# Expert tiles of a mixture-of-experts layer: TensorE turns the products, the DMA queue turns only the rows, and the down-projection follows one tile behind

## The chip, the cores and the metric

The kernel runs on one core of one Trainium2 chip. The metric is the device time of one execution in microseconds (us). A core has five engines that run their own instruction streams and meet through semaphores: TensorE (PE in the profile; its weight loads are PEld), VectorE (DVE), ScalarE (ACT), GpSimd (POOL) and SyncE (SP), which here only issues transfers. Sixteen DMA engines move data. A name with a q (SPq, POOLq, PEldq) is the instruction queue or sequencer of that engine.

## The reference

The input is 8 batches of 256 rows of 512 numbers. Four blocks follow one another, each on a layer norm of its input and each added to it: attention over a context, a gated feed-forward, a retention-like mixer, and a mixture of experts. Only the last one is touched:

```python
logits = einsum('th,eh->te', x, gate_w)          # T = 2048 rows, E = 8 experts
topk_w, topk_idx = top_k(softmax(logits), 2)     # two experts for each row
cw = zeros((T, 8)).at[arange(T)[:, None], topk_idx].add(topk_w / topk_w.sum(-1))
for e in range(8):
    g, u = split(x @ w1[e], 2)                   # 512 -> 352 and 352
    moe += cw[:, e] * (silu(g) * u @ w2[e])      # 352 -> 512
out = x + moe + shared(x)
```

## The kernel before

The kernel works the four blocks off in order. In the last one the shared expert is computed densely (`shared_up`, `shared_down`). For the eight experts, GpSimd has scattered every normalised row twice, once for each chosen expert, into a DRAM buffer `sorted_x`, where each expert's rows begin at a multiple of 128. That makes 39 tiles (`SLOTS`) of 128 rows, each with one expert. A row is stored as two float16 parts, high and low, so that three float16 products make up one float32 product. The hidden products are split in the same way.

A tile i goes through these steps, each on its engine:

- SP transposes the tile's rows from DRAM into `xgT` with a transposing transfer (`turn_rows`, L451). There are three buffers, and the transfer for tile i waits until TensorE has used tile i-3.
- TensorE multiplies them with the expert's gate and up weights in 24 matmuls of 352 columns (`tile_up`, L944 and L945), into one of two pairs of banks.
- ACT makes `tg = silu(gate)` (`tile_silu`, L1181), DVE `th = tg * up` (`tile_product`, L1690), ACT the high part of `th` (`tile_part_hi`, L1187), DVE the low part (`tile_part_lo`, L1695). The 352 columns are padded to 384.
- SP transposes both parts with a second transposing transfer, from `th_parts` to `thT` (`turn_hidden`, L457). It needs the low part. SP's queue alternates between the two kinds of transfer, hidden tile i and then rows of tile i+3.
- TensorE multiplies `thT` with the down weights in 9 matmuls of 512 columns into bank 4 (`tile_down`, L955). In TensorE's order this is two tiles behind: up(i), down(i-2), up(i+1), down(i-1).
- ACT scales bank 4 by the row's weight into one of three buffers `ty` (`tile_y`, L1192; the profile calls it `xn`, whose memory it takes). This waits until GpSimd has let a buffer go.
- GpSimd adds the 128 rows to the output in DRAM with an indirect transfer that accumulates (L596). Each waits until the one before has landed, since two tiles may hold the same row.

Which expert a tile has is known only at run time. TensorE's sequencer reads it from memory into a register (`value_load`, L961), and addresses the weights with it. The tiles run in a loop of 12 tiles a lap (`pe.Fori`, L976); each lap begins with three such reads. `experts` holds the split weights of all experts; those of experts 2 to 7 are loaded by ACT's queue at the start of tiles 0, 1, 4, 7, 10 and 13 (`load_expert`, L1174), each waiting for the load before, 2.2 MB each. `hold` is a semaphore wait of the sequencer that is an instruction of its own.

Of the kernel before, what the change touches and what calls it, by code (L numbers as in the profile page):

```python
# [5 lines left out]
def build_decoder_pair(nc, x_in, ctx_in, mask_in, l0_gate, l0_up, l0_down, l0_gscale, l0_uscale, l0_dscale,  # L6
                       wh_in, wg_in, wo_in, gamma_in, beta_in, router_in, w1_in, w2_in, sw1_in, sw2_in, sw3_in,
                       decay_in, out):
    F32, F16 = mybir.dt.float32, mybir.dt.float16
# [3 lines left out]
    P = 128  # L13
# [30 lines left out]
    with ctx_stack as top:  # L44
        def sb(scope, name, shape, dt):
            return scope.enter_context(nc.sbuf_tensor(name, shape, dt))
# [11 lines left out]
        def done(s, n):  # L58
            return n + 1 + next(free for t, free in free_at_start.values() if t is s)
# [154 lines left out]
        thT = sb(moe, "thT", [P, 2, 6, P], F16)  # L214
# [3 lines left out]
        th_parts = sb(moe, "th_parts", [P, 2, 2, 3 * P], F16)  # L218
# [58 lines left out]
        h_turned = [loads[6 + i] for i in range(2)]  # L277
# [6 lines left out]

        def h_turns(i):
            return 32 + 16 * (i // 2) + 16
# [69 lines left out]
        def _(sp):  # L356
# [96 lines left out]
            def turn_hidden(i):  # L453
                sp.wait_ge(t_tlo, done(t_tlo, i))
                if i >= 2:
                    sp.wait_ge(t_y, i - 1)
                sp.dma_start_transpose(thT[:, i % 2], th_parts[:, i % 2].rearrange("p s c -> p (s c)")).then_inc(h_turned[i % 2], 16)  # L457

# [8 lines left out]
            for i in range(SLOTS):  # L467
                turn_hidden(i)
                if i + XR < SLOTS:
                    turn_rows(i + XR)  # L470
# [132 lines left out]
        def _(pe):  # L603
# [345 lines left out]
            def tile_down(i, expert, half, turns):  # L949
                pe.wait_ge(h_turned[half], turns)  # L950
                hold(pe, t_ycopy, room(t_ycopy, i))
                block = experts[:, EXPERTS - 1 - expert, :].rearrange("p (k s u) -> p k s u", k=KC, s=2)
                for c in range(3):
                    for n, (part, w) in enumerate(((0, 0), (0, 1), (1, 0))):
                        last = pe.matmul(bank[4][:], thT[:, half, part * 3 + c, :],  # L955
                                         block[:, :, w, 2 * HID + c * P:2 * HID + (c + 1) * P],
                                         start=(c == 0 and n == 0), stop=(c == 2 and n == 2))
                last.then_inc(t_y, 1)
# [15 lines left out]
            tile_up(1, loaded_expert(1), 1, x_turns(1), 1)  # L974
            LAPS = (SLOTS - 2) // LAP
            with pe.Fori(0, LAPS) as lap:  # L976
                older, old = expert_of(lap * LAP), expert_of(lap * LAP + 1)
                expert = loaded_expert(lap * LAP + 2)
                for s in range(LAP):
                    i = lap * LAP + (s + 2)  # L980
                    tile_up(i, expert, (s + 2) % XR, lap * (16 * LAP // XR) + x_turns(s + 2), s % 2)
# [5 lines left out]
            older, old, expert = expert_of(rest), expert_of(rest + 1), loaded_expert(rest + 2)  # L987
            for i in range(rest + 2, SLOTS):
# [3 lines left out]
                tile_down(i - 2, older, i % 2, h_turns(i - 2))  # L992
                older, old, expert = old, expert, next_expert
            tile_down(SLOTS - 2, older, SLOTS % 2, h_turns(SLOTS - 2))
            tile_down(SLOTS - 1, old, (SLOTS - 1) % 2, h_turns(SLOTS - 1))


        @block.scalar
        def _(act):
# [205 lines left out]
            tile_part_hi(0)  # L1205
            for i in range(1, SLOTS):
# [3 lines left out]
            tile_y(SLOTS - 2)  # L1210
# [4 lines left out]
        def _(dve):  # L1215
# [477 lines left out]
            def tile_part_lo(i):  # L1693
                dve.wait_ge(t_thi, i + 1)
                dve.tensor_tensor(th_parts[:, i % 2, 1, :], th[:], th_parts[:, i % 2, 0, :], ALU.subtract).then_inc(t_tlo, 1)  # L1695

            dve.wait_ge(filled, 4)
            for i in range(SLOTS):
                tile_product(i)
                tile_part_lo(i)  # L1700

# [40 lines left out]
```

## Time and profile before

| what | value |
|---|---|
| median of 3 runs | 1017.35 us (1013.89 to 1021.64) |
| profiled execution | 1020.03 us |
| its span, first to last instruction | 1018.3 us |
| mean granted TensorE clock | 0.947 |
| TensorE matmuls busy | 879.3 us, 86% of the span |
| DVE, ACT, POOL busy | 495.8, 294.7 and 216.7 us |
| expert tiles, from the first L944 to the end | about 749.5 to 1018.3 us |

The span is one profiled execution, and the time of that execution is 1.7 us longer than its span; it lies 2.7 us above the median of the runs. Times in the rows are us from the start of the span. The duration of a matmul in a row runs from its start to its end, and matmuls overlap, so the distance between starts tells TensorE's pace.

### The profile page before, as it was taken

What the parts mean: (1) busy time and instruction counts of PE and PEld (TensorE: products, weight loads), DVE (VectorE), ACT (ScalarE), POOL (GpSimd) and SP (SyncE); (2) the same over time, 40 slices, a digit from 0 to 9 for tenths busy, and PEclk for the clock granted to TensorE, in tenths of its full rate; (3) what the DMA queues carried; (4) which work ended last, traced back from release to release, by engine and by line L of the source; (5) the groups of instructions that cost most, each with busy time, mean ns of one, the idle gap of its engine ahead of it and who ended that gap; (6) DMA issues with size and microseconds to landing.
All of it is one profiled execution on the core that took longest, in us unless ns stands there. A gap on an engine that the chain in (4) does not pass through costs nothing. (4 is left out here: it accounts for less than half of the span.)

```text
span 1018.3 us, 14823 instructions
## 1 busy us (share of the span) xinstructions
PE 879.3 (86%) x4527; PEld 475.7 (47%) x4528; DVE 495.8 (49%) x887; ACT 294.7 (29%) x485; POOL 216.7 (21%) x207
## 2 busy tenths in 40 slices
PE   0898777899999999879969998799998989989980
PEld 0666433344444434445545554554444545555540
DVE  3489778657677566542137888643221111111110
ACT  0322221234444444422402333321102222222320
POOL 1222044300000000000025553026201112232222
PEclk9999898999999999979989999599998999999996
DMA  8612123236555564192020111734759999987763
GB/s 287 158 31 62 31 63 93 91 105 201 181 187 191 184 200 139 30 352 85 0 86 21 41 41 42 280 144 186 199 193 263 196 231 159 129 129 120 122 102 42
DMA packets 148456, 137.39 MB, mean 135 GB/s; under 512 B 85240, under 2 KB 109816, under 8 KB 148416
## 3 DMA queue, kind: packets, MB, share of 16 engines
q1 hardware_dynamic: 137072, 104.86, 36.5%
q0 software_dynamic: 8176, 18.65, 10.0%
q10 hardware_dynamic: 3168, 13.37, 3.8%
q8 instruction: 23, 0.38, 0.1%
q14 instruction: 17, 0.14, 0.0%
HBM read 63.84 MB, written 55.12 MB: 117 GB/s over the span
## 5 line engine op out<-in xcount | busy, mean ns | idle before, releaser
L689 PE MATMUL bank<-xT_hi,wq 128*128 (+1 forms) x384 | 146.9, 383 | 6.6 <-DVE xT_lo L1370 3.8
L689 PE MATMUL bank<-xT_lo,wq 128*128 (+1 forms) x384 | 146.6, 382 | 0.0
L944 PE MATMUL bank<-experts,xgT 128*128 x468 | 142.1, 316 | 3.8 <-issue 3.8
L945 PE MATMUL bank<-experts,xgT 128*128 x468 | 141.9, 316 | 0.0
L596 POOL DMA_INDIRECT out<-xn,tail x39 | 61.1, 1566 | 228.8 <-DMA out<-xn,tail 166.4
L955 PE MATMUL bank<-experts,thT 128*128 x351 | 87.1, 396 | 18.1 <-DMA thT<-th_parts 10.8
L1690 DVE SCALAR_TENSOR_TENSOR th<-bank,tg 128x352 f32<-128x352 f32 x39 | 20.5, 525 | 168.3 <-ACT tg L1181 168.2
L710 PE MATMUL bank<-wq,fT_hi 128*128 128x512 f16 x192 | 75.0, 391 | 17.4 <-DVE fT_lo L1383 12.9
L710 PE MATMUL bank<-wq,fT_lo 128*128 128x512 f16 x192 | 75.0, 390 | 0.0
L491 POOL TENSOR_SCALAR vareps<-meanvar 128x2 f32<-128x2 f32 (+1 forms) x16 | 6.1, 379 | 311.6 <-DVE meanvar L1305 236.5
L689 PEld LDWEIGHTS bank<-xT_hi,wq 128*128 128x128 f16 x384 | 38.0, 99 | 53.6 <-DVE xT_lo L1370 3.9
L955 PEld LDWEIGHTS bank<-experts,thT 128*128 128x128 f16 x351 | 35.2, 101 | 59.3 <-issue 27.2
L944 PEld LDWEIGHTS bank<-experts,xgT 128*128 128x128 f16 x468 | 46.3, 99 | 32.7 <-issue 6.6
L1378 DVE SCALAR_TENSOR_TENSOR fused<-bank,uscale,silu 128x512 f32<-128x512 f32 x48 | 35.8, 747 | 49.6 <-issue 28.3
L900 PE MATMUL bank<-xT_hi,sw_split 128*128 128x512 f16 (+1 forms) x192 | 59.8, 391 | 0.0
L945 PEld LDWEIGHTS bank<-experts,xgT 128*128 128x128 f16 x468 | 46.4, 99 | 27.3 <-issue 0.6
L689 PEld LDWEIGHTS bank<-xT_lo,wq 128*128 128x128 f16 x384 | 37.9, 99 | 44.5 <-issue 1.6
L1062 ACT ACTIVATE fT_hi<-fused 128x512 f16<-128x512 f32 x48 | 30.2, 630 | 90.9 <-DVE fused L1378 90.9
L1383 DVE TENSOR_TENSOR fT_lo<-fused,fT_hi 128x512 f16<-128x512 f32 x48 | 39.1, 814 | 32.4 <-ACT fT_hi L1062 32.4
L1192 ACT ACTIVATE xn<-bank,tail 128x512 f32<-128x512 f32 x39 | 26.8, 687 | 71.8 <-POOLq L595 56.2
L1181 ACT ACTIVATE tg<-bank 128x352 f32<-128x352 f32 x39 | 18.1, 463 | 100.1 <-PE bank L945 93.0
L1363 DVE SCALAR_TENSOR_TENSOR unit_split<-unit_f,unit_split 128x1088 f16<-128x1088 f32 x32 | 41.0, 1283 | 9.7 <-ACT unit_split L1044 9.7
(223 smaller groups left out, 1542.4 us busy)
## 6 DMA issues: line engine op xcount, KB each, us to landing
split_w<-unit_split SPq DMA_DIRECT2D x32, 544.0 KB, 3.1
experts<-split_w ACTq DMA_DIRECT2D x6, 2176.0 KB, 9.7
unit_f<-in_L_ffn_w SPq DMA_DIRECT2D x32, 352.0 KB, 3.7
sorted_x<-pad_row SPq DMA_DIRECT2D x3, 3341.0 KB, 25.5
experts<-split_w SPq DMA_DIRECT2D x2, 2176.0 KB, 19.6
x_res<-in_x SPq DMA_DIRECT2D x8, 512.0 KB, 9.0
ctx_nat<-in_ctx SPq DMA_DIRECT2D x8, 512.0 KB, 10.1
unit_f<-in_L_ffn_w SPq DMA_DIRECT2D x32, 128.0 KB, 3.5
```

The costliest lines, as they stand in the source:

```text
L596: pool.indirect_dma_start(out, bass.IndirectOffsetOnAxis(tail[:, i, 0:1], 0), ty[:, i % YR, :], None, compute_op=ALU.add,).then_inc(t_y_ad ...
L689: last = pe.matmul(bank[at][:], wq[:, c, (t * KC + k) * P:(t * KC + k + 1) * P], part[:, k, bass.ds(g * GW, GW)], start=(k == 0 and part i ...
L710: last = pe.matmul(bank[4 + i][:], part[:, c % FR, i * P:(i + 1) * P], wq[:, c, 2 * DIM:QW], start=(c == 0 and part is fT_hi), stop=(c == ...
L900: last = pe.matmul(bank[at][0:rows, :], w1_part(w, k, t * HID + c * P, rows), part[:, k, m * GW:(m + 1) * GW], start=(k == 0 and i == 0), ...
L944: pe.matmul(bank[2 * half][:, 0:HID], rows, experts[:, EXPERTS - 1 - expert, at:at + HID], start=first, stop=end)
L945: last = pe.matmul(bank[2 * half + 1][:, 0:HID], rows, experts[:, EXPERTS - 1 - expert, at + HID:at + 2 * HID], start=first, stop=end)
L955: last = pe.matmul(bank[4][:], thT[:, half, part * 3 + c, :], block[:, :, w, 2 * HID + c * P:2 * HID + (c + 1) * P], start=(c == 0 and n = ...
L1062: act.activation(fT_hi[:, c % FR, :], fused[:, c % 2, :], ACT.Copy).then_inc(b_fhi, 1)
L1192: act.activation(ty[:, i % YR, :], bank[4][:], ACT.Copy, scale=tail[:, i, 1:2].bitcast(F32)).then_inc(t_ycopy, 1)
L1363: dve.scalar_tensor_tensor(unit_split[:, slot, 1, :], unit_f32[:, slot, :], WS, unit_split[:, slot, 0, :], ALU.mult, ALU.subtract).then_in ...
L1378: dve.scalar_tensor_tensor(fused[:, c % 2, :], bank[2 + slot][:], uscale[:, c:c + 1], silu[:, slot, :], ALU.mult, ALU.mult).then_inc(b_fus ...
L1383: dve.tensor_tensor(fT_lo[:, c % FR, :], fused[:, c % 2, :], fT_hi[:, c % FR, :], ALU.subtract).then_inc(b_flo, 1)
```

## The change

The second transposing transfer goes. Instead TensorE transposes the two parts of the hidden products itself: six matmuls of 128 columns with the identity as the moving operand, high and low part added up in bank 5 (`tile_hidden`, which calls `transpose_parts`, a function that is used elsewhere in the kernel already). ACT then makes the high part of the transposed product from bank 5 (`tile_h_hi`), and DVE the low part (`tile_h_lo`). `th_parts`, `thT_hi` and `thT_lo` have one buffer each. TensorE's order becomes up(i), down(i-1), hidden(i), and each lap begins with two reads of an expert's number where there were three. On SP only the transposing transfers of the rows are left.

```diff
-            def turn_hidden(i):
-                sp.wait_ge(t_tlo, done(t_tlo, i))
-                if i >= 2:
-                    sp.wait_ge(t_y, i - 1)
-                sp.dma_start_transpose(thT[:, i % 2], th_parts[:, i % 2].rearrange("p s c -> p (s c)")).then_inc(h_turned[i % 2], 16)
...
-            for i in range(SLOTS):
-                turn_hidden(i)
-                if i + XR < SLOTS:
-                    turn_rows(i + XR)
+            for i in range(XR, SLOTS):
+                turn_rows(i)
...
+            def tile_hidden(i):
+                pe.wait_ge(t_tlo, done(t_tlo, i))
+                pe.wait_ge(t_hlo, room(t_hlo, i))
+                for c in range(3):
+                    last = transpose_parts(bank[5][:, c * P:(c + 1) * P], th_parts, c)
+                last.then_inc(t_hT, 1)
+
+            def tile_down(i, expert):
+                pe.wait_ge(t_hlo, done(t_hlo, i))
                 hold(pe, t_ycopy, room(t_ycopy, i))
...
-            tile_up(1, loaded_expert(1), 1, x_turns(1), 1)
-            LAPS = (SLOTS - 2) // LAP
+            tile_hidden(0)
+            LAPS = (SLOTS - 1) // LAP
             with pe.Fori(0, LAPS) as lap:
-                older, old = expert_of(lap * LAP), expert_of(lap * LAP + 1)
-                expert = loaded_expert(lap * LAP + 2)
+                old = expert_of(lap * LAP)
+                expert = loaded_expert(lap * LAP + 1)
                 for s in range(LAP):
...
-                    tile_down(lap * LAP + s, older, s % 2, lap * (16 * LAP // 2) + h_turns(s))
-                    older, old, expert = old, expert, next_expert
+                    tile_down(lap * LAP + s, old)
+                    tile_hidden(i)
+                    old, expert = expert, next_expert
...
             def tile_part_hi(i):
                 act.wait_ge(t_h, done(t_h, i))
-                if i >= 2:
-                    act.wait_ge(h_turned[i % 2], h_turns(i - 2))
-                act.activation(th_parts[:, i % 2, 0, :], th[:], ACT.Copy).then_inc(t_thi, 1)
+                act.wait_ge(t_hT, room(t_hT, i))
+                act.activation(th_parts[:, 0, :], th[:], ACT.Copy).then_inc(t_thi, 1)
+
+            def tile_h_hi(i):
+                act.wait_ge(t_hT, done(t_hT, i))
+                act.activation(thT_hi[:].rearrange("p k c -> p (k c)"), bank[5][:, 0:3 * P], ACT.Copy).then_inc(t_hhi, 1)
...
                 tile_silu(i)
                 tile_part_hi(i)
-                if i >= 2:
-                    tile_y(i - 2)
+                tile_y(i - 1)
+                tile_h_hi(i)
...
+            def tile_h_lo(i):
+                dve.wait_ge(t_hhi, i + 1)
+                dve.tensor_tensor(thT_lo[:].rearrange("p k c -> p (k c)"), bank[5][:, 0:3 * P],
+                                  thT_hi[:].rearrange("p k c -> p (k c)"), ALU.subtract).then_inc(t_hlo, 1)
```

TensorE, the end of a lap of the loop and the start of the next, before. L955 is `tile_down`, L976 the loop's branch, L961 the read of an expert's number, L944 and L945 `tile_up`, and ISA stands for the sequencer's register instructions and waits:

```order
L955 MATMUL bank4<-experts,thT 128x512
L955 ISA
L955 MATMUL bank4<-experts,thT 128x512 x2
L976 REGISTER_ALU
L976 COMPARE_AND_BRANCH
L961 TENSOR_LOAD tile_expert_i
L961 ISA x2
L961 TENSOR_LOAD tile_expert_i
L961 ISA x2
L961 TENSOR_LOAD tile_expert_i
L961 ISA x2
L327 ISA
```

The same place in the changed kernel, whose line numbers are others: L952 is `tile_down`, L599 `transpose_parts`, L973 the branch, L958 the read, L934 `tile_up`:

```order
L952 MATMUL bank4<-experts,thT_hi 128x512
L952 MATMUL bank4<-experts,thT_lo 128x512
L940 REGISTER_ALU
L599 MATMUL bank5<-ident16,th_parts 128x128 [waits t_hlo,t_tlo]
L599 MATMUL bank5<-ident16,th_parts 128x128 x5
L973 REGISTER_ALU
L973 COMPARE_AND_BRANCH
L958 TENSOR_LOAD tile_expert_i
L958 ISA x2
L958 TENSOR_LOAD tile_expert_i
L958 ISA x2
L325 ISA
```

Six transposes with a wait for the low part (`t_tlo`) now stand between the down-projection and whatever comes next, the branch here and `tile_up` inside a lap; one read of an expert's number is gone from the lap's start.

ScalarE, the last three tiles before. L1181 is `tile_silu`, L1187 `tile_part_hi`, L1192 `tile_y`:

```order
L1181 ACTIVATE tg<-bank0 128x352 [waits t_h,t_gu]
L1187 ACTIVATE th_parts<-th 128x384 [waits loads6,t_h]
L1192 ACTIVATE xn<-bank4,tail 128x512 [waits t_y_left,t_y]
L1181 ACTIVATE tg<-bank2 128x352 [waits t_h,t_gu]
L1187 ACTIVATE th_parts<-th 128x384 [waits loads7,t_h]
```

The same in the changed kernel, where L1188 is `tile_h_hi`:

```order
L1179 ACTIVATE tg<-bank2 128x352 [waits t_h,t_gu]
L1184 ACTIVATE th_parts<-th 128x384 [waits t_hT,t_h]
L1193 ACTIVATE xn<-bank4,tail 128x512 [waits t_y_left,t_y]
L1188 ACTIVATE thT_hi<-bank5 128x384 [waits t_hT]
L1179 ACTIVATE tg<-bank0 128x352 [waits t_h,t_gu]
L1184 ACTIVATE th_parts<-th 128x384 [waits t_hT,t_h]
```

The new copy stands behind `tile_y`, and so behind GpSimd's release of a buffer (`t_y_left`); the wait for the transposing transfer (`loads6`, `loads7`) is one for TensorE's transposes (`t_hT`).

## Rows read from the trace of the kernel before

**Rows 1.** Costliest groups on the page, the down-projection: busy, mean ns, idle before, releaser

```profile
L955 PE MATMUL bank<-experts,thT 128*128 x351 | 87.1, 396 | 18.1 <-DMA thT<-th_parts 10.8
```

**Rows 2.** Two stretches: length, busy of each engine, PEclk, DMA share, GB/s

```profile
880.00:920.00 40.00, 37.32 (x211) 21.10 (x210) 7.02 (x13) 10.97 (x21) 11.69 (x8) 0.96 0.83 122
920.00:960.00 40.00, 40.00 (x241) 23.34 (x239) 8.21 (x15) 12.70 (x23) 10.98 (x8) 1.00 0.81 126
```

**Rows 3.** Timeline, GpSimd's accumulating transfers and one ScalarE copy: start, duration, idle before

```profile
776.58 0.69 ACT L1192 ACTIVATE xn<-bank,tail 128x512 f32<-128x512 f32 x1 [3.96 <-PE bank L955]
778.10 1.59 POOL L596 DMA_INDIRECT out<-xn,tail  x1 [9.60 <-ACT xn L1192]
...
863.32 1.55 POOL L596 DMA_INDIRECT out<-xn,tail  x1 [4.14 <-DMA out<-xn,tail]
...
1005.31 1.56 POOL L596 DMA_INDIRECT out<-xn,tail  x1 [4.04 <-DMA out<-xn,tail]
1010.60 1.55 POOL L596 DMA_INDIRECT out<-xn,tail  x1 [3.73 <-issue]
```

**Rows 4.** Waits from 740 us on: total us, times, longest

```profile
POOL out L596 <- DMA out<-xn,tail: 166.4, 35, 9.6
...
ACT xn L1192 <- POOLq L595: 56.2, 20, 5.5
```

**Rows 5.** Timeline of one tile, from TensorE's first matmul to the low part

```profile
882.67 0.31 PE L944 MATMUL bank<-experts,xgT 128*128 x1
...
886.25 2.11 PE L955 MATMUL bank<-experts,thT 128*128 x9
886.45 0.46 ACT L1181 ACTIVATE tg<-bank 128x352 f32<-128x352 f32 x1 [0.61 <-PE bank L945]
886.94 0.52 DVE L1690 SCALAR_TENSOR_TENSOR th<-bank,tg 128x352 f32<-128x352 f32 x1 [3.85 <-ACT tg L1181]
887.50 0.52 ACT L1187 ACTIVATE th_parts<-th 128x384 f16<-128x384 f32 x1 [0.59 <-DVE th L1690]
...
888.06 0.56 DVE L1695 TENSOR_TENSOR th_parts<-th,th_parts 128x384 f16<-128x384 f32 x1 [0.59 <-ACT th_parts L1187]
```

**Rows 6.** Timeline, `transpose_parts` (L609) in the third block, what stood behind and ahead of it

```profile
551.14 0.61 PE L609 MATMUL bank<-ident,row_parts 128*128 128x128 f16 x8
...
551.59 0.38 PE L801 MATMUL bank<-wgo_hi,xT_hi 128*128 128x512 f16 x1
...
635.83 0.69 DVE L1515 TENSOR_TENSOR row_parts<-xn,row_parts 128x512 f16<-128x512 f32 x1 [0.57 <-ACT row_parts L1122]
...
636.57 0.62 PE L609 MATMUL bank<-ident,row_parts 128*128 128x128 f16 x8 [3.69 <-DVE row_parts L1515]
```

**Rows 7.** Around the loop's branch at 909 us: TensorE's timeline, then its sequencer (min/median/max ns, first to last start)

```profile
908.58 2.11 PE L955 MATMUL bank<-experts,thT 128*128 x9
...
913.34 0.32 PE L944 MATMUL bank<-experts,xgT 128*128 x1 [2.64 <-issue]
...
918.61 2.10 PE L955 MATMUL bank<-experts,thT 128*128 x9
...
L976 PEldq COMPARE_BRANCH  x1: 207/207/207, 909.3 to 909.3; - x1
...
L961 PEldq TENSOR_LOAD <-tile_expert_i x3: 300/309/897, 909.7 to 911.8; - x3
...
L328 PEldq EVENT_SEMAPHORE  x3: 51/51/2625, 905.8 to 913.0; - x3
```

**Rows 8.** Timeline, the low part of tile 0, and tile 1 from its silu on

```profile
755.02 0.56 DVE L1695 TENSOR_TENSOR th_parts<-th,th_parts 128x384 f16<-128x384 f32 x1 [0.65 <-ACT th_parts L1187]
...
762.14 0.46 ACT L1181 ACTIVATE tg<-bank 128x352 f32<-128x352 f32 x1 [7.15 <-DMA experts<-split_w]
...
763.75 0.56 DVE L1695 TENSOR_TENSOR th_parts<-th,th_parts 128x384 f16<-128x384 f32 x1 [0.59 <-ACT th_parts L1187]
```

**Rows 9.** DMA queues from 786 to 794 us, behind an expert's load: packets, MB, share

```profile
q1 hardware_dynamic: 3928, 0.97, 93.2%
```

More of the change, by code:

```diff
@@ L213, in build_decoder_pair @@
         xgT = sb(moe, "xgT", [P, XR, 2 * KC, P], F16)
-        thT = sb(moe, "thT", [P, 2, 6, P], F16)
+        thT_hi = sb(moe, "thT_hi", [P, 3, P], F16)
+        thT_lo = sb(moe, "thT_lo", [P, 3, P], F16)
         tail = sb(moe, "tail", [P, SLOTS, 2], U32)
@@ L217, in build_decoder_pair @@
         th = sb(moe, "th", [P, 3 * P], F32)
-        th_parts = sb(moe, "th_parts", [P, 2, 2, 3 * P], F16)
+        th_parts = sb(moe, "th_parts", [P, 2, 3 * P], F16)
         ty = xn
@@ L276, in build_decoder_pair @@
         tail_loaded = loads[5]
-        h_turned = [loads[6 + i] for i in range(2)]
         d_weighted = sem("d_weighted")
@@ L283, in x_turns @@
             return 32 + 16 * (i // XR) + 16
-        def h_turns(i):
-            return 32 + 16 * (i // 2) + 16
+        t_hT, t_hhi, t_hlo = sem("t_hT", 1), sem("t_hhi"), sem("t_hlo", 1)
         t_y, t_ycopy = sem("t_y"), sem("t_ycopy", 1)
@@ L947, in tile_up @@
                 last.then_inc(t_gu, 1)
-            def tile_down(i, expert, half, turns):
-                pe.wait_ge(h_turned[half], turns)
+            def tile_hidden(i):
[6 more added lines that the diff above has]
+                pe.wait_ge(t_hlo, done(t_hlo, i))
                 hold(pe, t_ycopy, room(t_ycopy, i))
@@ L953, in tile_down @@
                 for c in range(3):
-                    for n, (part, w) in enumerate(((0, 0), (0, 1), (1, 0))):
-                        last = pe.matmul(bank[4][:], thT[:, half, part * 3 + c, :],
+                    for n, (part, w) in enumerate(((thT_hi, 0), (thT_hi, 1), (thT_lo, 0))):
+                        last = pe.matmul(bank[4][:], part[:, c, :],
                                          block[:, :, w, 2 * HID + c * P:2 * HID + (c + 1) * P],
@@ L973, in _ @@
             pe.wait_ge(d_acc, done(d_acc, TILES - 1))
-            tile_up(1, loaded_expert(1), 1, x_turns(1), 1)
-            LAPS = (SLOTS - 2) // LAP
+            tile_hidden(0)
+            LAPS = (SLOTS - 1) // LAP
             with pe.Fori(0, LAPS) as lap:
-                older, old = expert_of(lap * LAP), expert_of(lap * LAP + 1)
-                expert = loaded_expert(lap * LAP + 2)
+                old = expert_of(lap * LAP)
+                expert = loaded_expert(lap * LAP + 1)
                 for s in range(LAP):
-                    i = lap * LAP + (s + 2)
-                    tile_up(i, expert, (s + 2) % XR, lap * (16 * LAP // XR) + x_turns(s + 2), s % 2)
+                    i = lap * LAP + (s + 1)
+                    tile_up(i, expert, (s + 1) % XR, lap * (16 * LAP // XR) + x_turns(s + 1), (s + 1) % 2)
                     if s < LAP - 1:
                         next_expert = loaded_expert(i + 1)
-                    tile_down(lap * LAP + s, older, s % 2, lap * (16 * LAP // 2) + h_turns(s))
-                    older, old, expert = old, expert, next_expert
+                    tile_down(lap * LAP + s, old)
+                    tile_hidden(i)
+                    old, expert = expert, next_expert
             rest = LAPS * LAP
-            older, old, expert = expert_of(rest), expert_of(rest + 1), loaded_expert(rest + 2)
-            for i in range(rest + 2, SLOTS):
+            old, expert = expert_of(rest), loaded_expert(rest + 1)
+            for i in range(rest + 1, SLOTS):
                 tile_up(i, expert, i % XR, x_turns(i), i % 2)
@@ L991, in _ @@
                     next_expert = loaded_expert(i + 1)
[L992 to L995, printed above, removed]
+                tile_down(i - 1, old)
+                tile_hidden(i)
+                old, expert = expert, next_expert
+            tile_down(SLOTS - 1, old)
         @block.scalar
@@ L1205, in _ @@
             tile_part_hi(0)
+            tile_h_hi(0)
             for i in range(1, SLOTS):
@@ L1209, in _ @@
                 tile_steps(i)
-            tile_y(SLOTS - 2)
             tile_y(SLOTS - 1)
@@ L1694, in tile_part_lo @@
                 dve.wait_ge(t_thi, i + 1)
-                dve.tensor_tensor(th_parts[:, i % 2, 1, :], th[:], th_parts[:, i % 2, 0, :], ALU.subtract).then_inc(t_tlo, 1)
+                dve.tensor_tensor(th_parts[:, 1, :], th[:], th_parts[:, 0, :], ALU.subtract).then_inc(t_tlo, 1)
+            def tile_h_lo(i):
+                dve.wait_ge(t_hhi, i + 1)
+                dve.tensor_tensor(thT_lo[:].rearrange("p k c -> p (k c)"), bank[5][:, 0:3 * P],
+                                  thT_hi[:].rearrange("p k c -> p (k c)"), ALU.subtract).then_inc(t_hlo, 1)
             dve.wait_ge(filled, 4)
@@ L1700, in _ @@
                 tile_part_lo(i)
+                tile_h_lo(i)
 INPUTS = ["x", "ctx_2048", "mask_BxS2_bk0", "L0_ffn_gate_w", "L0_ffn_up_w", "L0_ffn_down_w", "L0_ffn_gate_scale",
```

## The prediction, made before the change was run

> **What bounds the kernel now.** I read the stretches of the expert tiles first. From 920 to 960 us TensorE is busy all 40 us [rows 2], so it looks like the bound. The timeline of GpSimd's accumulating transfers says otherwise [rows 3]. From the one at 778.10 us to the last at 1010.60 there are 37 periods in 232.5 us, 6.28 us each, and the waits show that this is a chain: GpSimd waited 35 times for its own transfer to land, 166.4 us in total, and ScalarE 20 times, 56.2 us, for GpSimd to free a `ty` buffer [rows 4]. For the transposed hidden products TensorE waited only 10.8 us in all [rows 1]. The chain's floor is the 5.29 us from 1005.31 to 1010.60, with TensorE already done. Before 863.32 it is slower: 11 periods from 778.10 take 85.2 us, 7.7 each, around the loads of the experts, behind which the transposing transfers pile up (3928 packets, 93.2% of 8 us, [rows 9]). TensorE's own tile takes 5.6 us with its short pauses (four tiles in the 22.3 us from its down group at 886.25 to that at 908.58, [rows 5, 7]). So two chains lie side by side, GpSimd's slightly in front.
>
> **What the change takes away.** 39 transposing transfers, TensorE's 10.8 us of waiting for them, and their share of the pile-up: 6 of the 14 blocks that a tile transposes. All of this lies beside GpSimd's chain or loosens it. It is worth something only if TensorE's chain stays shorter.
>
> **What it adds for each tile.** So far TensorE ran the down-projection of an older tile and the next tile's up-projection while ACT and DVE made `th`. Now hidden(i) stands between them and waits for the low part of the same tile, so up(i+1) can't start before it. That closes a loop through four engines, and its length is read from one tile [rows 5]. From TensorE's first matmul (882.67) to silu (886.45) are 3.78 us, and from there to the end of the low part (888.06 + 0.56 = 888.62) 2.17 us: together 5.95. down(i-1) lies inside the 2.17 us (9 matmuls, 2.11 us from 886.25), which leaves a pause of some 0.3 us. Then come the pickup and the six transposes. After the low part of the rows ended at 636.52, the first transpose began at 636.57, 0.05 us later [rows 6]; eight of them took 0.45 us to the next matmul's start (551.14 to 551.59), so six take 0.34. That gives 5.95 + 0.05 + 0.34 = **6.34 us** as the lower bound. The sequencer may make it longer: it stands in the wait, has nothing prepared, and must put out twelve instructions of hidden(i), then waits, registers and the first up matmul. After the branch it took 0.34 us from its last wait, at 913.0, to the first matmul at 913.34 [rows 7]. With an estimated 0.35 to 0.4 us for the twelve before (as long as TensorE itself needs for them) this is 0.75 instead of 0.39 us after the release, and **6.70 us** is the upper bound. No row shows such a pickup whole, so I take 6.5, between the two. Nothing can be gained here: four steps that ran beside TensorE now stand in its loop.
>
> The Trainium skill (TensorE: Matmul & The Clock Gate, section Back-to-back issue gap) gives about 81 ns for a matmul of 128 columns in a stream with its weight loads, which by an estimate from that page makes 0.49 us of the six; [rows 6] show 56 ns. By the page the sum would come out 36 x 0.15 = 5.4 us longer.
>
> The two new copies, `tile_h_hi` and `tile_h_lo`, cost about 0.55 and 0.6 us (the same shape as `tile_part_hi` and the low part, [rows 5]), but have until down(i), a whole up(i+1) later. They are covered by its 3.6 us. `tile_h_hi` stands behind `tile_y` on ACT, which is done before the transposes are (down(i-1) ends 1.9 us after silu begins, and the copy takes 0.69 us; the transposes end at about 2.7), unless GpSimd holds the buffers. On SP, rows no longer wait behind hidden tiles; that is free.
>
> **The lap's edge.** The read of experts' numbers is slow. In the sequencer's rows the branch stands at 909.3 us, three reads follow, and the next matmul comes at 913.34 after a pause of 2.64 us [rows 7]: about 1.1 us a read, 0.3 for the branch. Until now the sequencer is mostly ahead, and only this edge showed. Now it leaves the wait of hidden(i) with nothing ahead, so two reads and a branch are exposed each time, 2.4 us, at tiles 13, 25 and 37: 7.2 us. The ends are 1.5 us (both reads as fast as the fastest load of 0.30 us and as much again for registers) and 3.2 us (one load as slow as the 0.90 us in the row, and the pickup late). Also the clock: after that pause the 24 matmuls of tile 26 took from 913.34 to 918.61, 5.27 us, where those of tile 21 took 3.58 [rows 5, 7]. The granted clock of that stretch is 0.96, that of the next 1.00 [rows 2], so a part of them ran at 1.2 GHz instead of 2.4. I count 1.7 us at two of the three edges: 3.4 us.
>
> **The start.** Tile 1's silu waits until the load of an expert is done, 762.14, and its low part ends at 764.31 [rows 8]. The old order had put up(2) ahead of that. Now hidden(1) must follow 764.31, and up(2) starts at 764.8 at the earliest. Pauses of over 2 us before and behind hidden(0), whose low part ends at 755.58 [rows 8], may leave up(1) at the low clock, which makes it up to 768. I take 766.
>
> **The end.** After the first matmul of up(38): low part 5.95, transposes 0.55, `tile_h_hi` 0.57, `tile_h_lo` 0.6, down 0.05 + 2.11, `tile_y` 0.03 + 0.69, GpSimd's pickup 0.83 (776.58 + 0.69 to 778.10, [rows 3]), and 7.7 from the last transfer's start to the end of the span: 19.1 us.
>
> **Sum.** 766.0 + 36 x 6.5 + 7.2 + 3.4 + 19.1 = **1029.7 us** of span, against 1018.3: 11.4 us more. The profiled execution took 1020.03, which gives 1031.4; against the median of 1017.35 it is **1028.8, say 1029**. The bounds: 764.8 + 36 x 6.34 + 3 x 1.5 + 0 + 19.1 = 1016.6 (less 1.7), and 768 + 36 x 6.7 + 3 x 3.2 + 3 x 1.7 + 19.1 = 1043.0 (24.7 more), so 1016 to 1042 beside the median.
>
> **Rivals.**
> 1. GpSimd's chain keeps the end, and the change makes it shorter. For it speaks that this chain is in front today, and that the pile-up behind each load loses 6 of 14 blocks: 0.43 x 7.5 us = 3.2 us at each of four loads [rows 9], 13 us in all, giving 1004. Against it: the last accumulating transfer would have to start by 997.6, so TensorE's tile may take no more than (997.6 - 766 - 10.6 - 11.4) / 36 = 5.8 us, and [rows 5] already have 5.95 before the transposes. Chance 0.08.
> 2. GpSimd's chain and TensorE's add up. While the experts load, GpSimd stays as slow as now, at 7.7 us, and reaches its transfer 12 at 863 us; TensorE alone would bring it there at 848. The three `ty` buffers cover about two periods, 11 us. Beyond these `tile_y` waits and holds up `tile_h_hi` behind it, which it can't do today. That costs 4 us, up to 15 if the clock falls at each wait: 1033 to 1044. It decides from a lag of 11 us on. Chance 0.12.
> 3. The clock falls often. Each tile now has a short pause of TensorE. Today pauses of 0.3 us or less leave the clock full, and it fell behind 2.64 us [rows 7]. If every second tile ran its up-projection at 1.2 GHz in part, 18 x 1.7 = 31 us come on top: 1060. Chance 0.07. The Trainium skill (TensorE: Matmul & The Clock Gate, section A second HAM failure mode: psum-queue depth-cycling) tells of a kernel whose short pauses between groups of matmuls made the clock swing. By that rule this rival would be the outcome; no stretch of this trace with pauses that short shows it.
>
> **Chances.** Forecast 0.73, rivals 0.08, 0.12, 0.07. A change of 1% is 10.2 us, about what a measurement of this kernel can tell from none. The forecast has its middle just above that line and reaches from -2 to +25, so it gives 0.40 for slower by over 1% and 0.33 for within. With rivals 2 and 3 slower is 0.58, with rival 1 faster is 0.08, the rest 0.34. The range holds the forecast's bounds and rival 2: 1014 to 1044.
>
> **What would show it.** Right: `tile_up` starting every 6.3 to 6.7 us, each transposing group of TensorE released by DVE's low part; GpSimd released by ScalarE's copy and no longer by its own transfer in the second half; pauses of 2 us and more before tiles 13, 25 and 37. Wrong: a tile under 6.2 us, GpSimd still released by its transfer at the end, or up(2) starting well before 764 us.

## The result, and the profile after

The changed kernel takes 1027.46 us, the median of 6 runs (1025.01 to 1029.56), where the kernel before now stands at 1017.65 (6 runs). The ratio is 1.0103, with a 95% interval of 1.0074 to 1.0131: about 1% slower, as forecast (1029). The profiled execution took 1025.20 us, with a span of 1023.3.

The two profiled executions differ ahead of the expert tiles already. The first `tile_up` matmul stands at 744.47 us after and at 749.51 before, while nothing was changed there, so that much is from execution to execution. From there to the end of the span it is 278.8 us after and 268.8 before: 10.0 us more, in line with the medians. Where I compare traces below I count from that first matmul.

The timeline of one tile, in the middle of the stage, has the loop that the prediction drew (start, duration, engine, idle time before and its releaser):

```profile
880.45 0.46 ACT L1179 ACTIVATE tg<-bank 128x352 f32<-128x352 f32 x1 [3.13 <-PE bank L935]
880.94 0.53 DVE L1691 SCALAR_TENSOR_TENSOR th<-bank,tg 128x352 f32<-128x352 f32 x1 [3.03 <-ACT tg L1179]
881.50 0.52 ACT L1184 ACTIVATE th_parts<-th 128x384 f16<-128x384 f32 x1 [0.59 <-DVE th L1691]
882.05 0.56 DVE L1696 TENSOR_TENSOR th_parts<-th,th_parts 128x384 f16<-128x384 f32 x1 [0.59 <-ACT th_parts L1184]
882.39 0.69 ACT L1193 ACTIVATE xn<-bank,tail 128x512 f32<-128x512 f32 x1 [0.37 <-PE bank L952]
882.67 0.51 PE L599 MATMUL bank<-ident,th_parts 128*128 128x128 f16 x6 [0.32 <-DVE th_parts L1696]
883.04 0.32 PE L934 MATMUL bank<-experts,xgT 128*128 x1
883.22 0.49 ACT L1188 ACTIVATE thT_hi<-bank 128x384 f16<-128x384 f32 x1
...
883.74 0.56 DVE L1700 TENSOR_TENSOR thT_lo<-bank,thT_hi 128x384 f16<-128x384 f32 x1 [1.13 <-ACT thT_hi L1188]
...
886.83 0.46 ACT L1179 ACTIVATE tg<-bank 128x352 f32<-128x352 f32 x1 [3.13 <-PE bank L935]
```

TensorE's transposes start 0.06 us after DVE's low part, and the next tile's first matmul 0.37 us after them. From one silu to the next are 6.38 us, where the tiles around that of [rows 5] followed one another every 5.5.

The waits from 740 us on (total us, times, longest) show the exchange against [rows 4]: GpSimd is now released 16 times by ScalarE's copy, twice before, and ScalarE's copy waits for TensorE, no longer for GpSimd. TensorE waits for DVE's low part at 38 tiles:

```profile
POOL out L586 <- ACT xn L1193: 119.4, 16, 46.1
POOL out L586 <- DMA out<-xn,tail: 110.5, 21, 10.7
...
PEld bank L599 <- DVE th_parts L1696: 30.8, 38, 0.8
...
ACT xn L1193 <- PE bank L952: 17.0, 39, 3.0
PE bank L599 <- DVE th_parts L1696: 12.1, 38, 0.3
```

GpSimd's transfers, answering to [rows 3], show the handover. At 868.92 it still waits for its own transfer, and it goes on doing so until 918.17, though its periods are 6.2 to 6.5 us from 886.45 on. From 924.79 on ScalarE's copy releases it, and its period is TensorE's 6.4:

```profile
868.92 1.56 POOL L586 DMA_INDIRECT out<-xn,tail  x1 [4.13 <-DMA out<-xn,tail]
...
924.79 1.55 POOL L586 DMA_INDIRECT out<-xn,tail  x1 [5.06 <-ACT xn L1193]
...
1010.03 1.56 POOL L586 DMA_INDIRECT out<-xn,tail  x1 [4.83 <-ACT xn L1193]
1015.62 1.55 POOL L586 DMA_INDIRECT out<-xn,tail  x1 [4.03 <-DMA out<-xn,tail]
```

The edges of the loop, in TensorE's timeline at tiles 13, 25 and 37, all three now with a pause ([rows 7] had one of that size):

```profile
836.43 0.32 PE L934 MATMUL bank<-experts,xgT 128*128 x1 [2.87 <-issue]
...
917.55 0.32 PE L934 MATMUL bank<-experts,xgT 128*128 x1 [2.24 <-issue]
...
996.40 0.32 PE L934 MATMUL bank<-experts,xgT 128*128 x1 [1.66 <-issue]
```

And TensorE's clock behind the first two of them, and in tile 1 (stretch, busy times, PEclk, DMA share, GB/s):

```profile
836.40:841.70 5.30, 5.26 (x24) 3.04 (x25) 0.00 (x0) 0.00 (x0) 1.55 (x1) 0.68 0.98 339
917.50:921.20 3.70, 3.65 (x25) 2.48 (x26) 0.00 (x0) 0.00 (x0) 1.56 (x1) 1.00 0.33 24
752.00:760.00 8.00, 6.68 (x26) 3.67 (x27) 0.24 (x1) 0.12 (x1) 0.00 (x0) 0.57 0.80 257
```

After the pause of 2.87 us the next up-projection ran mostly at 1.2 GHz and took 5.3 us; after that of 2.24 it stayed at 2.4 GHz and took 3.6.

### The profile page after: what moved, and what is told of

It reads as the page before. It is cut to its first block and busy times, and to the rows that moved or that the text cites. A ratio compares the mean times of both kernels' runs of the same rounds, so it can differ in the third digit from the quotient of the medians.

```text
span 1023.3 us, 15301 instructions
## 1 busy us (share of the span) xinstructions
PE 890.8 (87%) x4761; PEld 483.5 (47%) x4762; DVE 516.4 (50%) x926; ACT 314.0 (31%) x524; POOL 216.4 (21%) x207
## 5 line engine op out<-in xcount | busy, mean ns | idle before, releaser
L934 PE MATMUL bank<-experts,xgT 128*128 x468 | 143.7, 320 | 9.0 <-issue 9.0
L935 PE MATMUL bank<-experts,xgT 128*128 x468 | 143.3, 319 | 0.0
L1691 DVE SCALAR_TENSOR_TENSOR th<-bank,tg 128x352 f32<-128x352 f32 x39 | 20.5, 525 | 134.1 <-ACT tg L1179 134.1
L952 PE MATMUL bank<-experts,thT_hi 128*128 x234 | 69.7, 379 | 1.4 <-DVE thT_lo L1700 1.4
L934 PEld LDWEIGHTS bank<-experts,xgT 128*128 128x128 f16 x468 | 46.4, 99 | 33.0 <-issue 10.0
L1047 ACT ACTIVATE silu<-bank,gscale 128x512 f32<-128x512 f32 x48 | 32.9, 685 | 42.3 <-PE bank L679 41.8
L952 PE MATMUL bank<-experts,thT_lo 128*128 x117 | 44.4, 379 | 0.0
## 6 DMA issues: line engine op xcount, KB each, us to landing
x_res<-in_x SPq DMA_DIRECT2D x8, 512.0 KB, 10.1
ctx_nat<-in_ctx SPq DMA_DIRECT2D x8, 512.0 KB, 10.6
```

The costliest lines, as they stand in the source:

```text
L934: pe.matmul(bank[2 * half][:, 0:HID], rows, experts[:, EXPERTS - 1 - expert, at:at + HID], start=first, stop=end)
L935: last = pe.matmul(bank[2 * half + 1][:, 0:HID], rows, experts[:, EXPERTS - 1 - expert, at + HID:at + 2 * HID], start=first, stop=end)
L952: last = pe.matmul(bank[4][:], part[:, c, :], block[:, :, w, 2 * HID + c * P:2 * HID + (c + 1) * P], start=(c == 0 and n == 0), stop=(c == ...
L1691: dve.scalar_tensor_tensor(th[:, 0:HID], bank[2 * (i % 2) + 1][:, 0:HID], 1.0 / WS, tg[:], ALU.mult, ALU.mult).then_inc(t_h, 1)
```

## The experiments

All ratios are against the kernel before on the same chip. The runs used several chips, on which the kernel before had medians from 1014.4 to 1018.0 us, so runs are compared by their ratios, and a difference of 2 or 3 us between the medians of two rows says nothing. "Two behind" is short for TensorE's order up(i), hidden(i-1), down(i-2).

| run | ratio | 95% interval | median us |
|---|---|---|---|
| the change | 1.0103 | 1.0074 to 1.0131 | 1027.46 |
| two behind | 1.0029 | 1.0004 to 1.0054 | 1017.29 |
| change, loop written out | 1.0052 | 1.0026 to 1.0078 | 1019.03 |
| change, no low part | 0.9962 | 0.9932 to 0.9992 | 1011.85 |
| before, half the adds | 0.9779 | 0.9737 to 0.9821 | 993.17 |
| change, half the adds | 1.0093 | 1.0058 to 1.0127 | 1025.94 |
| two behind, half the adds | 0.9822 | 0.9761 to 0.9883 | 998.15 |
| before, down one behind | 1.0128 | 1.0058 to 1.0198 | 1030.31 |
| two behind, no row transposes | 0.9889 | 0.9819 to 0.9959 | 1004.00 |
| two behind, written out, early start | 1.0002 | 0.9956 to 1.0047 | 1016.03 |
| two behind, rows issued mid-up | 0.9996 | 0.9960 to 1.0032 | 1017.29 |
| the same on the early start | 1.0017 | 0.9982 to 1.0052 | 1018.15 |
| two behind, written out, rows mid-up late | 1.0025 | 0.9996 to 1.0054 | 1018.50 |

### Which chain holds which kernel

GpSimd's chain is loosened by leaving out every second accumulating transfer, in three kernels.

```diff
                 if i:
-                    pool.wait_ge(t_y_added, 16 * i)
+                    pool.wait_ge(t_y_added, 16 * ((i + 1) // 2))
                     pool.sem_inc(t_y_left, 1)
+                if i % 2:
+                    continue
                 pool.indirect_dma_start(
```

> The kernel before, with the accumulating transfer of every odd tile left out, so that half of the tiles' results are missing from the output. Nothing else changes. If GpSimd's chain of transfers is what bounds the kernel before (theory A), its end falls back to TensorE's: the last up-projection some 5 to 10 us earlier because GpSimd no longer holds buffers, and the last transfer right behind its copy instead of 11 us later, so 998 to 1007 us. If TensorE bounds it (theory B), only the tail of a few us goes, 1012 to 1017.

> The changed kernel with the accumulating transfer of every odd tile left out, as in the run on the kernel before, which fell to 993 us; half of the tiles' results are missing from the output. Theory 1 (in the changed kernel TensorE's loop through ACT and DVE sets the end, GpSimd's chain has slack): nearly nothing happens, 1022 to 1027; at most the last transfer no longer waits for the one before it. Theory 3 (GpSimd's chain still holds it in the load phase): 5 us or more less.

The kernel before fell by 2.2% to 993 us, more than theory A gave; the changed one hardly moved against the change's own 1.0103. In the trace of the kernel before with half the adds GpSimd is never released by its own transfer any more, and TensorE runs its tiles at 5.5 us:

```profile
POOL out L598 <- ACT xn L1194: 232.6, 20, 44.7
```

So GpSimd's chain held the kernel before, with some 20 us of slack in TensorE's chain beneath it, and TensorE's chain holds the changed one. The 20 us are an upper figure: the experiment also takes half of that traffic off the DMA engines, and what share of the gain (2.2%, some 22 us) comes from that is not separated.

### The loop through four engines, or the transposes themselves

```diff
-                dve.tensor_tensor(th_parts[:, 1, :], th[:], th_parts[:, 0, :], ALU.subtract).then_inc(t_tlo, 1)
+                dve.sem_inc(t_tlo, 1)
...
-                    last = transpose_parts(bank[5][:, c * P:(c + 1) * P], th_parts, c)
+                    last = pe.matmul(bank[5][:, c * P:(c + 1) * P], th_parts[:, 0, c * P:(c + 1) * P], ident16[:], start=True, stop=True)
```

> The changed kernel without the low part of the hidden products before the transposes: DVE's subtraction (0.56 us) and three of the six transposing matmuls are left out, which makes the result coarser; DVE only signals. Theory 1 (loop through the engines): the loop is shorter by 0.56 + 0.03 + 3 x 0.056 = 0.76 us a tile, 6.43 to about 5.7, 36 x 0.76 = 27 us, and GpSimd's chain (5.3 to 5.6 us a tile and more around the loads) may take over near that: 1001 to 1010. Theory 2 (the matmuls' own time): 38 x 3 x 0.056 = 6 us less, 1021.

It came to 1011.85 us, 1.4% under the change, far beyond the 6 us that the three matmuls are worth and 2 us above theory 1's range. The tile fell from 6.38 to 5.84 us, not to 5.7: between the down group and the next tile's matmuls TensorE no longer waits at all, so its own work is the bound, and GpSimd is released by its own transfer 34 times. The timeline of TensorE has the down-projection's last pair at 873.65, the three transposes right behind it, and the next down group at 878.20:

```profile
873.65 0.59 PE L952 MATMUL bank<-experts,thT_hi 128*128 x2
874.09 0.38 PE L952 MATMUL bank<-experts,thT_lo 128*128 x1
874.30 0.33 PE L943 MATMUL bank<-ident,th_parts 128*128 128x128 f16 x3
878.20 0.59 PE L952 MATMUL bank<-experts,thT_hi 128*128 x2
```

The other way to open the loop keeps all work and moves the transposes one tile later:

```diff
+            tile_up(1, loaded_expert(1), 1, x_turns(1), 1)
-            tile_hidden(0)
+            tile_hidden(0, 0)
...
-                    tile_down(lap * LAP + s, old)
-                    tile_hidden(i)
+                    tile_hidden(lap * LAP + (s + 1), (s + 1) % 2)
+                    tile_down(lap * LAP + s, older, s % 2)
```

with two buffers each for `th_parts`, `thT_hi` and `thT_lo`.

> TensorE still transposes the hidden products, but one tile later: its order is up(i), hidden(i-1), down(i-2), with two buffers for the parts and for the transposed parts, as the kernel before had them. Theory 1 (the loop through the engines costs, not the transposes): TensorE no longer waits for the low part of the same tile, a tile costs it 3.58 + 0.34 + 1.92 = 5.84 us instead of the 6.43 measured, 33 x 0.6 = 20 us less than the changed kernel, and then GpSimd's chain of transfers, relieved of the hidden transposes, is close behind: 1004 to 1012 us. Theory 2 (the six matmuls and two more copies cost by themselves, by occupying the engines): about as the changed kernel, 1022 to 1028. Theory 3 (GpSimd's chain of accumulating transfers holds the end in every version): about 1015 to 1020, with GpSimd released by its own transfer to the end.

1017.29 us, ratio 1.0029 against 1.0103: some seven tenths of the loss are gone with all six matmuls and both copies still there. Theory 1 holds for what the change costs. What it forecast for this version is wrong, though: theory 3's range came true for it, no gain over the kernel before, though not its claim that GpSimd's chain holds every version. TensorE's tile is 5.85 us, and GpSimd's chain holds the end again (waits of that kernel):

```profile
POOL out L586 <- DMA out<-xn,tail: 163.3, 34, 10.5
...
ACT xn L1196 <- POOLq L585: 62.0, 17, 7.2
```

> The version with TensorE's transposes two tiles behind, which gave 1017, with the accumulating transfer of every odd tile left out (half of the results are missing). Its trace shows TensorE's tile at 5.86 us and GpSimd released by its own transfer 34 times. If GpSimd's chain holds that version, it falls as the kernel before did, to 996 to 1004 us, some 3 to 8 above the 993 of the kernel before with half the adds, since a tile costs TensorE 0.34 us more. If TensorE holds it, it stays at 1012 or above.

It fell to 998.15 us, ratio 0.9822, and settles that. By the ratios it stands 4 us above the kernel before with half the adds, where 36 x 0.34 = 12 us were to be expected for the six transposes. The traces show the rest. From the silu of tile 2 to that of tile 38 the kernel before with half the adds took 12.2 us more than 36 tiles of 5.52, mostly beside the experts' loads, where TensorE waited 10.1 us for transposed products; this version took only 5.7 us more than 36 tiles of 5.86, and nothing there waits for a hidden transpose in the queue.

### The edges of the loop

The loop is written out on TensorE, the tiles in Python's `for`:

```diff
-            LAPS = (SLOTS - 1) // LAP
-            with pe.Fori(0, LAPS) as lap:
...
+            LAPS = 0
```

> The changed kernel with the loop of 12 tiles a lap written out on TensorE, so that no branch and no double read of experts' numbers is left; one read for each tile, between up and down, stays. In the profile of the changed kernel the three edges (tiles 13, 25, 37) cost 4.7 + 2.4 + 1.8 = 8.9 us over an ordinary tile. Theory 1 (the edges are exposed because the sequencer stands in the wait of the transposes): 7 to 9 us less, 1018 to 1021. Rival (the pauses come from elsewhere, such as instruction loading, which a longer program makes more of): no less than 1025.

1019.03 us, ratio 1.0052 against 1.0103: 5 us by the ratios, and 7.5 by the stage in the two traces (271.3 against 278.8). The 8.4 between the medians compare two chips. The pauses of 2.87, 2.24 and 1.66 us are gone, and tiles run at 6.4 throughout but for two behind the experts' loads (8.0 and 8.8 us). The expected 7 to 9 us lies within what the runs can tell, at the upper end of it.

That it is the wait that exposes the edges was not tried by an edit of its own, but two traces bear on it. In two behind with half the adds, where TensorE waits for nothing in the middle of the stage, the three tiles behind an edge took 0.9, 1.3 and 0.8 us over the ordinary 5.86; in the change with half the adds, where it waits in every tile, 4.1, 2.4 and 1.8 us over 6.38.

### The other half of the change alone

The kernel before with both transposing transfers, but with up(i), down(i-1) on TensorE and `tile_y(i - 1)` on ACT:

```diff
-                    tile_down(lap * LAP + s, older, s % 2, lap * (16 * LAP // 2) + h_turns(s))
+                    tile_down(lap * LAP + s, old, s % 2, lap * (16 * LAP // 2) + h_turns(s))
```

> One part of the change alone: the kernel before, with both transposing transfers kept, but TensorE's down-projection one tile behind instead of two. TensorE then needs the transposed products of tile i-1 right after up(i). From the low part's end to the landed transfer are some 3.5 us in quiet stretches and up to 10 around an expert's load. Theory 1 (what counts is the way from up(i) to what TensorE next needs of it): TensorE waits about 0.5 us at each quiet tile and several us at each load, and the clock falls with it: 1030 to 1050, slower than the changed kernel. Rival (the transposed products are there in time anyway): 1015 to 1020.

1030.31 us, ratio 1.0128. The time was as forecast at the lower end, the place of the waits half wrong: a quiet tile has no wait (5.5 us), since the transposed products are there in time, but the tiles next to an expert's load take 14 to 16.5 us. TensorE's waits in that kernel, beside 10.8 us in [rows 1]:

```profile
PE bank L955 <- DMA thT<-th_parts: 41.8, 12, 9.0
```

So with the transposing transfers kept, one tile behind would have been no better. What the second tile of distance covered was the loads.

### Why GpSimd's chain did not become faster without the hidden transposes

From 860 to 910 us the DMA queues carry much less in the version two behind. Packets, MB and share, first of the kernel before, then of that version:

```profile
q1 hardware_dynamic: 16704, 4.13, 51.1%
```

```profile
q1 hardware_dynamic: 8935, 2.22, 23.7%
```

Still GpSimd's periods there are 5.7 to 6.2 us, against 5.4 to 5.9 before. In that version the row transpose is issued at the end of up(i), which falls on GpSimd's start:

```profile
871.41 1.55 POOL L586 DMA_INDIRECT out<-xn,tail  x1 [4.48 <-DMA out<-xn,tail]
871.58 0.46 ACT L1182 ACTIVATE tg<-bank 128x352 f32<-128x352 f32 x1
...
877.38 1.56 POOL L586 DMA_INDIRECT out<-xn,tail  x1 [4.42 <-DMA out<-xn,tail]
877.43 0.46 ACT L1182 ACTIVATE tg<-bank 128x352 f32<-128x352 f32 x1
```

> The version two tiles behind without the row transposes of tiles 3 to 38: every tile from the fourth on reads rows that an earlier tile left in the buffer, so most results are wrong, and no transposing transfer runs beside GpSimd's accumulating ones. The question is why GpSimd's chain did not become faster when the hidden transposes went: its periods were 6.0 to 6.1 us from 843 to 908 us, where the kernel before had 5.5 to 5.8 with twice the transposes. Theory P (the transfer of the rows, which in that version is issued just when GpSimd starts its own, slows it): periods between the loads and the end fall to 5.3 us as far as GpSimd is released by its transfer, TensorE's 5.86 us takes over, 998 to 1004 us. Theory Q (the transfer itself takes that long, whatever else runs): periods stay near 6, 1012 to 1017.

The edit drops `turn_rows` for tiles 3 to 38 and the waits for them:

```diff
-            for i in range(XR, SLOTS):
-                turn_rows(i)
```

1004 us, and GpSimd's periods fall to 5.4 to 5.6 in that stretch, still held by its own transfer:

```profile
866.01 1.56 POOL L584 DMA_INDIRECT out<-xn,tail  x1 [3.88 <-DMA out<-xn,tail]
871.50 1.55 POOL L584 DMA_INDIRECT out<-xn,tail  x1 [3.94 <-DMA out<-xn,tail]
877.03 1.56 POOL L584 DMA_INDIRECT out<-xn,tail  x1 [3.98 <-DMA out<-xn,tail]
```

The row transposes do slow it, by some 0.5 us a tile. Whether the moment of their issue matters was tried by a semaphore from the middle of `tile_up`:

```diff
-                    sp.wait_ge(t_gu, i - XR + 1)
+                    sp.wait_ge(t_mid, i - XR + 2)
...
+                    if k == 1:
+                        last.then_inc(t_mid, 1)
```

> The version two tiles behind with all its work, but the row transpose of tile i is issued in the middle of up(i-2) (after 12 of its 24 matmuls) instead of at the end of up(i-3): about 1.8 us ahead of the moment at which it fell on GpSimd's start. In the kernel before the row transposes were issued about 1 us ahead of GpSimd's start and its periods were 5.6. Theory P (the moment counts): periods of 5.5 to 5.7 from 843 to 908 us instead of 6.05, some 5 us less, 1010 to 1013, unless TensorE now waits for rows around the loads, since they are issued 4 us later. Theory Q: no change, 1015 to 1019.

1017.29 us again, but on another chip: the ratio is 0.9996 against 1.0029, some 3 us less, and the two intervals overlap, so the total decides nothing. The loads ate what might have been won: three tiles took 11 to 12 us, where the rows came too late. GpSimd's periods from 850 to 890 us were 5.4 to 5.9, against 5.7 to 6.2, which speaks for theory P.

> The same shift of the row transposes in the version with the written-out loop, the transposes behind the down-projection and the loads issued after a tile's steps (1016 us; there TensorE's end of up fell 1.6 us behind GpSimd's start, and periods were 5.7 to 5.9 and 5.5 to 6.3 later). Theory P: the row transposes now fall on GpSimd's start or just after, so no gain or a small loss, 1014 to 1020. Theory Q: no change, 1014 to 1018. A gain of over 5 us would speak for a third cause, TensorE waiting less.

1018.15, within theory P's range and 0.15 us above theory Q's, so it tells nothing apart. Its base version differs from two behind by three edits (loop written out; `tile_down` ahead of `tile_hidden`; `load_expert` after `tile_steps`):

```diff
-                tile_hidden(i - 1, (i - 1) % 2)
...
+                tile_hidden(i - 1, (i - 1) % 2)
```

> The version two tiles behind with three further edits: TensorE's loop is written out, the transposes stand behind the down-projection (up(i), down(i-2), hidden(i-1)), and ACT issues an expert's load after its steps for the tile instead of before, so that tile 1 no longer waits for the load of expert 2. If GpSimd's chain holds the end, what counts is when it starts and how fast it runs: it starts some 4 us earlier and no edge interrupts it, 1008 to 1013, and this would beat the kernel before. If the chain is slowed by TensorE's pace or by the row transposes' timing as in the version two behind (periods of 6.0 us between the loads and the middle), no gain: 1014 to 1018.

1016.03 us, ratio 1.0002: the expectation of no gain came true. GpSimd's chain began 19 us behind the first up matmul instead of 24, and gained nothing by it: the first two periods were 10.1 and 10.3 us, beside the loads.

> An attempt at a version that beats both kernels: two tiles behind, TensorE's loop written out, and the row transpose of tile i issued in the middle of up(i-2) only from tile 18 on, after the last expert's load, where TensorE no longer has to wait for rows. In the run with the shift for all tiles GpSimd's periods after the loads were 5.4 to 5.9 instead of 6.0 to 6.2, but TensorE waited 5 us at each of three loads. If GpSimd's chain holds the end (its periods count), about nine periods lose 0.5 us each: 1010 to 1014, 0.4% under the kernel before. If TensorE's 5.86 us a tile takes over, 1014 to 1017, no difference.

```diff
-                    sp.wait_ge(t_gu, i - XR + 1)
+                    sp.wait_ge(*((t_gu, i - XR + 1) if i < 18 else (t_mid, i - XR + 2)))
```

1018.50 us, ratio 1.0025: no gain, and above both expected ranges. Periods between tiles 13 and 21 were 5.6 to 6.2 us although the shift was in force. That doesn't speak against theory P, for in this run GpSimd itself ran later, and the shifted row transposes fell on its start again: at tiles 13 to 20 they were issued between 0.44 us before it and 0.11 behind, as here (SPq is the issue of the rows):

```profile
877.93 1.23 SPq L450 DMA_TRANSPOSE xgT<-sorted_x  x1
878.11 1.56 POOL L587 DMA_INDIRECT out<-xn,tail  x1 [4.59 <-DMA out<-xn,tail]
```

The changed kernel shows both cases in one trace. Its row transposes are issued at the end of up(i), where silu starts too. Issued 2.57 us behind GpSimd's start at 852.22, they left a period of 5.50 us; issued 0.38 us behind that at 886.45, one of 6.45:

```profile
852.22 1.55 POOL L586 DMA_INDIRECT out<-xn,tail  x1 [3.91 <-DMA out<-xn,tail]
854.80 0.46 ACT L1179 ACTIVATE tg<-bank 128x352 f32<-128x352 f32 x1 [3.22 <-PE bank L935]
...
886.45 1.55 POOL L586 DMA_INDIRECT out<-xn,tail  x1 [4.59 <-DMA out<-xn,tail]
886.83 0.46 ACT L1179 ACTIVATE tg<-bank 128x352 f32<-128x352 f32 x1 [3.13 <-PE bank L935]
...
892.90 1.56 POOL L586 DMA_INDIRECT out<-xn,tail  x1 [4.91 <-DMA out<-xn,tail]
```

The same holds across the seven traces of versions that transpose in TensorE and do all of the work (the change, the change written out, two behind, and the four variants of this section), for all 149 accumulating transfers behind the last load that have a row transpose near them. Where it was issued between 0.45 us before the transfer's start and 1.0 behind it, the transfer landed on average 5.31 us after its start (73 transfers); with 0.7 to 2.5 us before it took 4.89 us (28), with 0.45 to 0.7 before 5.00 (16), with 1.0 to 2.5 behind 5.08 (12), and with 2.5 to 4.7 behind 4.80 (20). So the moment does matter, by 0.4 to 0.5 us a tile. This is read within traces; no run changed the moment and left everything else in place, and no version with all of the work beat the kernel before.

## Why the prediction was right, point by point

- **Which chain is in front.** Held. GpSimd's chain held the kernel before (half the adds: 0.9779), TensorE's the changed one (1.0093). Understated was the distance: "two chains lie side by side, GpSimd's slightly in front". TensorE's chain in the kernel before had up to some 20 us of room. The handover also came later than the sign 'in the second half' has it: GpSimd's own transfer released it until 918.17 us.
- **The tile.** Bounds of 6.34 and 6.70 us, 6.5 taken. Measured 6.43 as the mean of the 33 ordinary tiles (from the silu at 766.27 to that at 1006.57 are 240.3 us for 36, less 28.0 for the three behind an edge), and 6.38 most often; about every third tile takes 0.1 us more ahead of its first up matmul. The lower bound was nearly it: the pickup after the wait was 0.06 us and TensorE was not held up by its sequencer. The six transposes took 0.37 us to the next matmul's start, close to the 0.34 by [rows 6]; the 0.49 estimated from the Trainium skill (TensorE: Matmul & The Clock Gate, section Back-to-back issue gap) was not borne out.
- **The edges.** 7.2 us for the reads and 3.4 for the clock, 10.6 in all; measured 4.7, 2.4 and 1.8 above a tile of 6.38, 8.9 in all. The pauses were 2.87, 2.24 and 1.66 us, the third under the 2 us named as a sign. The clock fell behind one of them, not two, and cost 1.7 us there (5.27 for the 24 matmuls against 3.58). What is left for reads and branches is 7.2 us, as forecast.
- **The start.** Forecast for up(2): 766.0, or 16.5 us behind the first up matmul. Measured 18.0 (762.48 - 744.47). The wait that the forecast started from, tile 1's silu behind an expert's load, was not the last one: the load let ScalarE go at about 759.3 us, and TensorE's up(1) ended half a us later and released silu. It was late because the clock had fallen (0.57 granted from 752 to 760 us) after pauses of 2.41 and 2.20 us. The forecast named this case, as its upper end.

```profile
759.88 0.46 ACT L1179 ACTIVATE tg<-bank 128x352 f32<-128x352 f32 x1 [8.24 <-PE bank L935]
```

- **The end.** 19.1 us forecast from up(38)'s first matmul (1002.78), 20.5 measured. The 1.4 us too few come from the last accumulating transfer, which had to wait for the one before it (the rows at 1010.03 and 1015.62 above); the sum had GpSimd free.
- **The sum.** From the first up matmul 280.2 us forecast, 278.8 measured. In parts: start +1.5, tiles and edges -4.3 (240.3 against 234.0 + 10.6), end +1.4. The loop of 6.34 to 6.70 us is the forecast's merit; that the total came within 1.4 us is partly luck, since the parts' misses cancel. In the chances, 0.40 + 0.12 + 0.07 for slower make 0.59, not 0.58.
- **Rival 1** (GpSimd's chain shortens and keeps the end) fell with the loop of 6.4 us. Its premise was half true: the two periods of 7.2 and 8.1 us behind a load became 5.5 to 6.2, but those beside a load got no shorter: 9.2 to 11.2 us before, 9.2 to 12.3 in the changed kernel.
- **Rival 2** (both chains add up) did not come. ScalarE's copy never waited for GpSimd in the changed kernel, though the lag of 11 us from which it was to decide was passed once: the transfer at 846.75 started 13.3 us after its copy had ended.
- **Rival 3** (the clock swings) did not come either. From 845 to 960 us the granted clock is 1.00, with a pause of 0.3 us in each tile. The swinging clock that the Trainium skill (TensorE: Matmul & The Clock Gate, section A second HAM failure mode: psum-queue depth-cycling) tells of another kernel was not seen here.

## What to carry to other kernels

When TensorE takes over a step that needs what other engines have just made from its last output, lay that step one tile behind, else the way through all of them becomes the length of a tile: here 6.4 us instead of 5.85 for the same steps. Before replacing a transfer, look which chain is in front: the hidden transposes lay beside a chain of accumulating transfers, so even the arrangement without the loop won nothing. And where TensorE waits at the end of a lap, expect what the sequencer does at the loop's edge, register loads above all, to show: 1.8 to 4.7 us an edge here, against 0.8 to 1.3 where it had not waited.

## What the runs showed of the hardware that was not expected

- The accumulating transfer's round does not follow the DMA engines' load. From 860 to 908 us, with the transposing queue at 23.7% instead of 51.1%, its period was 6.05 us on average instead of 5.62, and only without any transposes did it come to 5.4 to 5.6 us. What it goes with in seven traces is the moment at which the row transposes are issued: 5.31 us to landing with the issue on the transfer's start, 4.80 to 4.89 with the issue well before or behind it.
- TensorE began 0.06 us after DVE's last write at 38 tiles in a row, though its sequencer had stood in the wait: the twelve instructions behind the wait cost nothing visible.
- How long a pause was does not by itself tell whether the clock fell. In the changed kernel pauses of 2.24 and 1.66 us left it at 2.4 GHz and one of 2.87 us did not. In two behind it fell after pauses of 2.07 and 2.28 us (0.68 and 0.70 granted in the 5.3 us that followed), in the change without the low part it stayed full (1.00) after 2.37 us and fell (0.68) after 2.43. In tile 1 of the changed kernel it fell after two pauses of 2.41 and 2.20 us with 0.5 us of work between them.
